# Fourth layer of a convolution chain: pair products written as two runs, and a new order of the second shared product and the residuals

### Which function is being tuned?

```python
w1_eff = einsum('e,eoihw->oihw', alpha, w1)      # 10 experts
w2_eff = einsum('e,eoihw->oihw', alpha, w2)
out = relu(_bn(_conv3x3(xn, w1_eff), bn1...))    # xn = _gn(x)
out = _bn(_conv3x3(out, w2_eff), bn2...)
x = x + relu(out + xn)
```

### Which lines change?

Own products of the two outputs of a pair no longer alternate by column in the bank: even outputs go to its first 256 elements, odd ones to its last 256. VectorE's `join` and last sum read the bank through `from_halves`. In the second convolution TensorE issues shared product 1 behind own products 0. ScalarE makes residuals 0 and 1 ahead of the first shared eviction and residual n + 2 behind eviction n; before, residual n came behind eviction n.

```diff
+        def from_halves(bank, h=slice(0, BANK // 2)):
+            return bank.rearrange("p (o n) -> p n o", o=2)[:, h, :]
...
-                            last = nc.tensor.matmul(ps[C * r:C * (r + 1), bank, W * q.start + par:W * q.stop:2], table,
+                            last = nc.tensor.matmul(ps[C * r:C * (r + 1), bank, BANK // 2 * par + W // 2 * q.start:BANK // 2 * par + W // 2 * q.stop], table,
                                                     buf[:, q0 + q.start:q0 + q.stop, x0:x0 + W - 1:2],
...
             shared_ahead(0)
             for n in range(CH):
-                if n + 1 < CH:
+                if 0 < n < CH - 1:
                     shared_ahead(n + 1)
...
                     own_products(n, cw["l3b"], pair_w[1], wide, bank=ac_bank(CH + n)).then_inc(l3b_full, 1)
+                    if n == 0:
+                        shared_ahead(1)
...
+            def residual(n):
+                nc.scalar.activation(skip[:, BANK * n:BANK * (n + 1)], flat(n), ACT.Identity, bias=skip_bias, scale=rstd).then_inc(l3_skip, 1)
+
+            act.wait_ge(l3_bias, 1)
+            residual(0)
+            residual(1)
             for n in range(CH):
                 act.wait_ge(l3_shared, n + 1)
                 if n >= 2:
                     act.wait_ge(l3_part, n - 1)
                 nc.scalar.activation(shared[:, n % 2, :], ps[:, shared_bank(n), 0:BANK // 2], ACT.Copy, scale=bn_s[:, 3:4]
                                      ).then_inc(shared_ev, 1)
-                if n == 0:
-                    act.wait_ge(l3_bias, 1)
-                nc.scalar.activation(skip[:, BANK * n:BANK * (n + 1)], flat(n), ACT.Identity, bias=skip_bias, scale=rstd).then_inc(l3_skip, 1)
+                if n + 2 < CH:
+                    residual(n + 2)
...
-                nc.vector.tensor_tensor(as_pairs(summed[:, n % 2, :]), as_pairs(ps[:, ac_bank(n), :]), both(shared[:, n % 2, :]), ALU.add
+                nc.vector.tensor_tensor(as_pairs(summed[:, n % 2, :]), from_halves(ps[:, ac_bank(n), :]), both(shared[:, n % 2, :]), ALU.add
...
-                    bank, part, x = ps[:, ac_bank(CH + n), :], skip[:, BANK * n:BANK * (n + 1)], flat(n)
+                    bank, part, x = from_halves(ps[:, ac_bank(CH + n), :]), skip[:, BANK * n:BANK * (n + 1)], flat(n)
...
-                    bank = ps[:, ac_bank(CH + n), BANK // 2 * h:BANK // 2 * (h + 1)]
+                    bank = from_halves(ps[:, ac_bank(CH + n), :], slice(BANK // 4 * h, BANK // 4 * (h + 1)))
...
-                nc.vector.scalar_tensor_tensor(part, bank, bn_s[:, 3:4], part, ALU.mult, ALU.add).then_inc(l3_sum, 1)
+                nc.vector.scalar_tensor_tensor(as_pairs(part), bank, bn_s[:, 3:4], as_pairs(part), ALU.mult, ALU.add).then_inc(l3_sum, 1)
```

### What does the profiler show before the change?

How to read it: one execution, slowest core, us unless ns; L and a number is a source line. 1 busy time by engine, 2 the same in 40 slices (tenths; PEclk the granted TensorE clock), 3 DMA queues, 4 the chain that set the end, 5 groups by cost and what they waited for, 6 DMA issues and landing times.

```text
span 308.9 us, 10045 instructions; the slowest of 8 cores (307.4 to 308.9 us)
## 1 busy us (share of the span) xinstructions
PE 297.3 (96%) x4366; PEld 202.3 (65%) x4366; DVE 204.7 (66%) x385; ACT 146.7 (47%) x275; POOL 129.5 (42%) x171
## 2 busy tenths in 40 slices
PE   8989999999999998899999999999999999899995
PEld 3589999999599893767873423335433334478694
DVE  2650568244696679785107809966999799897565
ACT  1076159788568582476342045200875300474841
POOL 2091077574943467273001052000900485692463
PEclk9999999999999999999999999999999999999999
DMA  6999603933343009304420004700036200037633
GB/s 177 287 332 317 163 2 107 230 111 103 77 117 82 4 2 284 79 4 96 98 67 2 0 0 97 177 11 0 3 78 142 65 0 2 2 80 183 161 137 138
DMA packets 11212, 31.04 MB, mean 100 GB/s; under 512 B 1856, under 2 KB 3392, under 8 KB 10592
## 3 DMA queue, kind: packets, MB, share of 16 engines
q1 hardware_dynamic: 11120, 30.27, 36.7%
q0 software_dynamic: 48, 0.13, 0.1%
HBM read 12.92 MB, written 2.10 MB: 49 GB/s over the span
## 4 chain that ended last, share of the span: by engine, by line
PE 69%; DVE 13%; issue 6%; DMA 4%; ACT 2%; SPq 2%; POOL 2%; POOLq 0%; ACTq 0%; DVEq 0%
PE ps L767 21%; PE ps L682 10%; PE ps L782 7%; PE ps L640 6%; PE ps L651 5%; PE ps L806 4%; DMA arena<-q_toeplitz 3%; DVE xs L1553 3%; PE ps L615 2%; PE ps L698 2%; PE ps L706 2%; DVE xs L1562 1%; PE ps L900 1%; PE ps L693 1%; PE ps L792 1%
## 5 line engine op out<-in xcount | busy, mean ns | idle before, releaser
L767 PE MATMUL ps<-arena 128*32 128x512 f32 (+3 forms) x840 | 84.4, 556 | 0.4 <-DMA arena<-arena 0.3
L767 PEld LDWEIGHTS ps<-arena 128*32 128x32 f32 x840 | 32.0, 108 | 50.2 <-issue 47.2
L682 PE MATMUL ps<-arena,tv 128*64 128x64 f32 x512 | 33.0, 223 | 0.0
L682 PE MATMUL ps<-arena,tk 128*64 128x64 f32 x512 | 33.0, 223 | 0.0
L682 PEld LDWEIGHTS ps<-arena,tk 128*64 128x64 f32 x512 | 31.2, 138 | 1.5 <-issue 0.4
L682 PEld LDWEIGHTS ps<-arena,tv 128*64 128x64 f32 x512 | 31.3, 138 | 1.1 <-issue 1.1
L1056 ACT ACTIVATE arena<-ps 64x512 f32<-64x512 f32 (+1 forms) x40 | 23.5, 588 | 17.4 <-PE ps L682 16.9
L1325 DVE TENSOR_TENSOR arena<-ps,arena 64x256 f32<-64x256 f32 x32 | 13.5, 422 | 15.7 <-ACT arena L1056 15.4
L1794 POOL TENSOR_TENSOR xs<-xs,arena 128x256 f32<-128x256 f32 x16 | 13.9, 897 | 22.6 <-DVE xs L1553 22.6
L577 PE MATMUL ps<-tk 128*128 128x512 f32 (+1 forms) x42 | 21.6, 652 | 1.5 <-DVE tk L1381 1.5
L1027 ACT ACTIVATE arena<-xs,small 128x512 f32<-128x512 f32 (+2 forms) x18 | 12.1, 756 | 22.1 <-DVE small L1291 22.1
(11 more groups left out here) (174 smaller groups left out, 606.5 us busy)
## 6 DMA issues: line engine op xcount, KB each, us to landing
arena<-arena SPq DMA_DIRECT2D x32, 132.0 KB, 2.4
arena<-arena SPq DMA_DIRECT2D x16, 196.0 KB, 3.0
arena<-arena SPq DMA_DIRECT2D x10, 288.0 KB, 5.0
arena<-arena SPq DMA_DIRECT2D x10, 287.0 KB, 5.1
arena<-k_toeplitz SPq DMA_DIRECT2D x1, 2048.0 KB, 16.4
tv<-v_table SPq DMA_DIRECT2D x2, 1024.0 KB, 21.2
xs<-x_rows SPq DMA_DIRECT2D x8, 256.0 KB, 3.7
arena<-arena SPq DMA_DIRECT2D x16, 119.0 KB, 2.3
```

The costliest lines, as they stand in the source:

```text
L682: last = nc.tensor.matmul(ps[NF * v:NF * (v + 1), b, c:BANK:NCH], t[:, h, ch0 + c, :], kvt[:, slot_pair(half, cc, h), odd, v, ch0 - CC * c ...
L767: last = nc.tensor.matmul(ps[C * r:C * (r + 1), n if bank is None else bank, W * q.start:W * q.stop], w[:, r, dx, :], buf[:, q0 + q.start: ...
```

### What were the times without the change?

| | |
|---|---|
| time, median of 3 | 310.59 us |
| profiled execution: its own time | 310.72 us |
| its span, slowest of 8 cores | 308.9 us (307.4 to 308.9) |
| TensorE busy | 297.3 us, 96% |
| VectorE busy | 204.7 us, 66% |
| ScalarE busy | 146.7 us, 47% |
| GpSimd busy | 129.5 us, 42% |
| mean granted TensorE clock, each core | 0.998 to 1.0 |

### What happened to the run time?

New time over old: 1.0043, so close to no change.

The changed kernel takes 311.58 us (median of 13 runs, 310.99 to 313.2); the kernel before, run beside it, 310.44 us (310.01 to 310.85). The ratio is 1.0043, 95% interval 1.0029 to 1.0058: slower by 0.3 to 0.6%.

The account below looks back on a forecast made before the run. TensorE was taken to set the pace in the fourth layer's second convolution, VectorE and ScalarE in the first. Terms +1.1 - 0.9 - 0.15 summed to about zero: 310.65 us, range 310.0 to 311.6.

Parts of the forecast that it names:

- The late start: Second convolution, fourth layer: eviction behind two residuals moves shared product 2 from 289.18 to 290.25, 1.1 us lost.
- The gain that was to pay for it: Second convolution: own products written as runs save 0.15 us a chunk, 0.9 us over six chunks after shared product 2.
- That 0.15: First convolution, fourth layer: only the own products at 269.81 lead the chain; cheaper ones save another 0.15 us.
- The rival that I named: Own products' reading of every second column is the cost: nothing comes back, 311.6 us; slower overall given 0.32.
- VectorE's reads: VectorE's reads of the bank as two halves: counted as unchanged, same elements.
- TensorE's new order: Second convolution: own products 0 fill the 0.51 us wait before shared product 1; TensorE reaches shared product 2 about 0.6 us sooner.

### Why was the prediction wrong?

**The outcome and its cause.** I forecast 310.65 us, no change; it is 311.58 beside 310.44, slower by 0.4%. The cause is ScalarE's new order in the second convolution. A shared product is TensorE's middle tap for both columns of a pair, the own products are the other taps; ScalarE's eviction copies a shared product out of its bank, and a residual is ScalarE's normalized x plus bias for a chunk. Residuals 0 and 1 now stand ahead of the first eviction of a shared product, and shared product 2 may not overwrite its bank before that eviction is done. Putting that order alone into the old kernel gives 311.72 us (ratio 1.0050, 1.0034 to 1.0066), the whole loss; taking it alone out of the changed kernel gives 310.25 us (ratio 0.9999 to before).

**The late start: right in mechanism and size.** I worked out that two residuals of about 0.73 us each in the queue would move shared product 2 from 289.18 to 290.25, 1.1 us later. Counted from the layer's first normalization on VectorE it moved from 23.03 to 23.14 us to 24.16 to 24.22 us on the eight cores, 1.1 us, and TensorE idles 1.6 us in front of it (over 1.5 forecast).

**The gain that was to pay for it: the step that failed.** I took alternate-column writing to be why eight own products need 0.47 us where eight shared ones need 0.43, and counted on 0.15 us for each of six chunks, 0.9 us, and another 0.15 in the first convolution. With the runs written whole and nothing else changed, 32 own products still take 1.84 to 1.91 us and the kernel 310.47 us (ratio 1.0000, 0.9988 to 1.0013). From shared product 2 to the end of the span, the old kernel takes 19.72 us on its slowest core (42.84 - 23.12) and the changed one 19.65 on its own (43.85 - 24.20): 0.07 us came back, not 0.9. The first convolution gained nothing either: its last rectification starts 21.4 to 21.5 us into the layer in both. That 0.15 would not have come even with cheaper own products: with the own products reading neighbouring columns, at 1.74 us, that rectification starts no sooner (21.4 to 21.7 us).

**What makes own products dear.** The rival that I named, the reading of every second column, which the change leaves in place. With 64 neighbouring columns read instead, and the accumulation and the two weight tables kept, 32 own products take 1.74 us, within 2% of four times 0.43. The time of that rival, 311.6 us, is the one that came; with its 1.1 us on the 310.59 us measured ahead of the prediction it should have read 311.7, and the measured difference is 1.14 us (311.58 - 310.44). Own and shared products of the kernel before could not tell reading from writing: the own ones do both at a step of two, the shared ones neither. I gave writing the better chance without a row for it.

The Trainium skill, "SBUF — State Buffer", section "Door 1: The DMA port swizzle", states that "any non-contiguous PSUM access pattern significantly slows down matmuls", and of SBUF that "how far you can stride for free depends on dtype: 4 fp32, 8 bf16, 16 int8". The runs here show the reverse at a step of two 32-bit floats: writing PSUM so cost nothing (310.47 us against 310.41), reading SBUF so cost 0.11 us of 1.85. The measurements decide for these shapes.

**VectorE's reads: right.** I counted its reads of the bank as two halves as unchanged. Its addition takes 683 ns from two halves and 684 from the bank in order; its last sum 750 and 749.

**TensorE's new order: it fills the gap, but gains little.** TensorE now issues own products 0 ahead of shared product 1, and the 0.5 us gap ahead of shared product 1 did go. With ScalarE's old order kept, that moves shared product 2 from 23.1 to 22.8 us into the layer, 0.3 us, since the eviction then ends last; with the new order it moves nothing.

### What carries over to other kernels?

When a producer runs ahead into a bank of two, the eviction that frees the bank comes before any other work of its engine: two harmless-looking operations of 0.73 us ahead of it delayed TensorE by 1.1 us, and under 0.1 us of that came back. Before a layout change is credited with a gap in matmul rates, separate the read pattern from the write pattern, for instance with one run that reads dense data. When a wait on shared semaphores is put down to a transfer, check which count the instruction waits for; here the named transfer only raised a count that was already enough.

### What was not expected of the hardware?

In the run that read neighbouring columns, TensorE stood idle for 2.5 us on all eight cores ahead of shared product 2. On five of them the granted clock fell to 0.50, the 1.2 GHz level, for most of the step behind that (from shared product 2 to the next shared product 3.5 to 3.8 us instead of 2.2) and came back to 1.00 by the end of the next one; on three it stayed at 1.00. After the 1.6 us of the changed kernel's profiled execution it stayed at 1.00 on all eight. Why only five fell, the traces do not show.

The runs of the changed kernel spread over 2.2 us (310.99 to 313.2) and those of the kernel before over 0.8 us. A large part of it lies outside the cores' spans: the longest core of a run of the changed kernel took 309.1 to 310.2 us, and the run of 313.2 us had 309.7. What makes the spread stays open.
